# Each 512-column down matmul of an eight-core mixer and feed-forward kernel made as two of 256 columns

## The chip, the cores and the metric

The kernel runs on the eight cores of one Trainium2 chip. Every core runs the same program on its own two tiles of 128 rows of activations and on its own four heads of the mixer; nothing passes between the cores. The metric is the device time of one execution, in microseconds, of the slowest of the eight cores. Smaller is better. Profiles are of the slowest core of one profiled execution.

## The reference

The input x has the shape (8, 256, 512), so there are 2048 rows of 512 numbers, 256 on each core. Two residual parts follow each other:

```python
x = x + tanh(g_xattn[0]) * mixer(ctx, ctx, layernorm(x), ssm_kernel, D, 8)
x = x + tanh(g_ffn[0]) * ffn(layernorm(x))

def ffn(x):                                # six blocks
    for i in range(6):
        h = gelu(x @ W1[i].T + B1[i])      # 512 -> 2048, exact gelu
        x = h @ W2[i].T + B2[i] + x        # 2048 -> 512
        if i < 5:
            x = layernorm(x) * LN_G[i] + LN_B[i]
    return x
```

The mixer is a long convolution over products of context entries, weighted by the normalised x. The change lies in the second product of the feed-forward block, `h @ W2[i].T`, which the kernel calls "down"; the first is "up".

## The kernel before, in words

The 256 rows of a core are two tiles of 128, called A and B. The mixer comes first and takes about 50 us, then the six feed-forward layers follow. In a layer the hidden width of 2048 is cut into 16 tiles of 128 hidden units, with index t. `up(L, t, who)` computes hidden tile t, with hidden units on the partitions, for the rows of A, of B, or of both together. `down(L, t, X)` adds the share of hidden tile t to the outputs of tile X. The outputs of A stand in one PSUM bank and those of B in another (`ACC_BANKS`), 128 rows by 512 columns of fp32, which fills a bank of each partition. The accumulation runs over all 16 tiles t.

Most products work on numbers split in two: a number is held as a rounded high part and a low rest, both of type fp32r, and a product is the sum of three matmuls (high by high, high by low, low by high). So `down` is three matmuls at lines 581, 582 and 583. The stationary operand is a 128 by 128 piece of the hidden activations (`h_hi` or `h_lo`) and the moving operand is 512 columns of W2 (`w2_hi` or `w2_lo`). The combined `up` of both tiles is twelve matmuls at lines 566 to 568: four pieces of the contraction by three, with the stationary operand a 128 by 128 piece of W1 and the moving operand the 256 columns of the transposed activations (`xT_hi` or `xT_lo`). In each of the three-matmul groups the first two have the same stationary operand. The first hidden tiles of a layer, seven in the first and three in the others, are computed for A and for B apart, in plain fp32 from unsplit weights (line 554, four matmuls that the trace shows as eight records).

The order on TensorE is written out by hand in `steps(L)`: `up` of later tiles stands between `down` of earlier ones, the `down` of A follows its `up` by two tiles, and eight or more `down` of B stand at the end of the layer, where no `up` is left. The bank of A is finished there first: after `down(L, 15, A)` come six `down` of B, then the transposes of the next layer's normalised A (`turn`, line 532), then two more `down` of B, and then the next layer's `up` of A.

The other engines work around this. VectorE reads the finished sums (line 926), makes the layer norm (lines 930 to 940, with the reciprocal root on GpSimd at lines 777 and 778), and makes the low parts of the weights (`split_lo`, line 370) and most low parts of the hidden tiles (`hidden_lo`, line 385). ScalarE makes the gelu (lines 689 and 690) and the high parts of the weights (line 674). SyncE issues the loads of W1 and W2. Each `down` waits for the low part of its W2 piece and of its hidden tile, and signals `down_done` with its last matmul. VectorE's read of the finished sums waits for that, and so does ScalarE before it overwrites the W2 piece of the layer before.

Of the kernel before, what the change touches and what calls it, by code (L numbers as in the profile page):

```python
# [35 lines left out]
def mixer_mlp_kernel(nc, x, ctx_in, gates, taps, skip, w1, w2, bias1, bias2, gamma, beta, gamma_cols, beta_cols, out):  # L36
    NT, _, D = x.shape
    NL, NQ = w1.shape[0], w1.shape[1]
    HEADS = taps.shape[0]
    NH = 4 * NQ  # L40
# [80 lines left out]
    def cols(who):  # L121
        return slice(0, 2 * P) if who == BOTH else slice(who * P, (who + 1) * P)
# [35 lines left out]
    def lo_engine(L, t, who):  # L158
        return "pool" if who == A and (L == 0 or t > 0) else "dve"
# [21 lines left out]
    def unit_of(L, t, X):  # L181
        return (L, t, X) if t < plain(L) else (L, t, BOTH)

    with ExitStack() as ctx:
        def sb(name, shape, dt=F32, scope=ctx):
            return scope.enter_context(nc.sbuf_tensor(name, shape, dt))

        def sem(name):
            return ctx.enter_context(nc.semaphore(name))
# [8 lines left out]
        h_hi = sb("h_hi", [P, NH, 2 * P], F32R)  # L198
        h_lo = sb("h_lo", [P, NH, 2 * P], F32R)
# [44 lines left out]
        def w2_tile(which, t):  # L244
            part, at = w2_half(which, t)
            return part[:, at, :]
# [74 lines left out]
        down_done = sem("down_done")  # L321
# [51 lines left out]
        def wait_split(eng, item):  # L373
            eng.wait_ge(w_lo_ready[split_engine(item)], lo_no[item])
# [91 lines left out]
        def _(pe):  # L466
# [104 lines left out]
            def down(L, t, X):  # L571
                wait_split(pe, ("w2", L, t // 2))
                unit = unit_of(L, t, X)
                pe.wait_ge(h_ready[lo_engine(*unit)], h_no[unit])
                if L == 0 and t == 0:
                    if X == B:
                        pe.wait_ge(y_used, 4 * NT)
                acc = ps[:, ACC_BANKS[X], :]
                rows = cols(X)
                hi, lo = w2_tile("hi", t), w2_tile("lo", t)  # L580
                pe.matmul(acc, h_hi[:, t, rows], hi, start=(t == 0), stop=False)  # L581
                pe.matmul(acc, h_hi[:, t, rows], lo, start=False, stop=False)  # L582
                pe.matmul(acc, h_lo[:, t, rows], hi, start=False, stop=(t == NH - 1)).then_inc(down_done, 1)  # L583

            def keep_warm(count):

# [27 lines left out]
            for L in range(NL):  # L614
                for what, t, who in steps(L):
                    if what == "up":
                        up(L, t, who)
                    elif what == "down":
                        down(L, t, who)
                    elif what == "turn":  # L620
                        turn(t, who)
                    else:
                        turn_out(B)
# [463 lines left out]
```

## Time and profile before

| what | value |
|---|---|
| runs of the kernel before | 341.59, 342.21, 342.45 us (median 342.21) |
| the profiled execution, its own time | 341.98 us |
| its span, first to last instruction on the slowest core (core 4) | 339.0 us |
| spans of the eight cores | 336.1 to 339.0 us |
| TensorE matmuls: busy, share of span, records | 317.0 us, 94%, 1984 |
| TensorE weight loads: busy, share of span, records | 278.6 us, 82%, 1984 |
| VectorE, ScalarE, GpSimd busy | 237.4, 193.0, 104.8 us |
| HBM read | 56.70 MB |

The profiled execution's own time is about 3 us longer than its span, as the time also holds what lies around the first and the last instruction. A matmul and the weight load ahead of it are two records. The duration that stands with a matmul is that of one instruction from its start to its modelled end; matmuls overlap, so a row of matmuls advances by the distance from one start to the next, which is shorter than the duration. In what follows that distance is called the pitch.

### The profile page before, as it was taken

How to read it: one execution, taken by the hardware profiler on the slowest of the kernel's cores; microseconds unless marked ns; L12 is line 12 of the kernel's file. 1: busy time of each engine (PE TensorE's matmuls, PEld its weight loads, DVE VectorE, ACT ScalarE, POOL GpSimd, SP SyncE). 2: the span in 40 equal slices, each digit the busy share in tenths (PEclk: the TensorE clock that was granted, in tenths of full speed). 3: DMA queues.
4: the chain of work that ended last, by engine and by line, in shares of the span. 5: the costliest groups of instructions: out<-in, count | busy, mean ns of one | idle time of the engine just before them, and what ended most of it. 6: DMA issues, size and time to landing. Idle time of an engine off the chain costs nothing.

```text
span 339.0 us, 5455 instructions; the slowest of 8 cores (336.1 to 339.0 us)
## 1 busy us (share of the span) xinstructions
PE 317.0 (94%) x1984; PEld 278.6 (82%) x1984; DVE 237.4 (70%) x389; ACT 193.0 (57%) x380; POOL 104.8 (31%) x119
## 2 busy tenths in 40 slices
PE   5596867999999999999999999999999999998995
PEld 5374667989888899889999889998898998897984
DVE  3669997786467969369974579773599754799411
ACT  3056041687527959059884179781499750797420
POOL 3478473400019300048000084000390000794000
PEclk9599895999999999999999999999999999999999
DMA  7991003477951599703799205998137894065001
GB/s 146 308 261 70 1 0 124 132 228 263 262 204 29 208 276 309 260 7 126 249 296 338 80 10 207 257 326 241 49 126 245 270 313 135 0 219 155 2 0 62
DMA packets 11289, 57.56 MB, mean 170 GB/s; under 512 B 1792, under 2 KB 1792, under 8 KB 5120
## 3 DMA queue, kind: packets, MB, share of 16 engines
q1 hardware_dynamic: 11232, 57.22, 53.3%
q8 instruction: 16, 0.26, 0.3%
q0 software_dynamic: 32, 0.00, 0.3%
q14 instruction: 9, 0.07, 0.1%
HBM read 56.70 MB, written 0.52 MB: 169 GB/s over the span
## 4 chain that ended last, share of the span: by engine, by line
PE 81%; DVE 9%; DMA 4%; issue 2%; POOL 1%; ACT 1%; POOLq 0%; DVEq 0%
PE ps L581 13%; PE ps L583 12%; PE ps L582 12%; PE ps L554 10%; PE ps L566 10%; PE ps L567 9%; PE ps L568 9%; PE ps L508 3%; DMA skip_sb<-skip 3%; DVE summed L898 2%; DMA w_raw<-w 2%; PE ps L532 1%; DVE w_lo L370 1%; DVE prod L883 1%; DVE prod L886 1%
## 5 line engine op out<-in xcount | busy, mean ns | idle before, releaser
L566 PE MATMUL ps<-xT_hi,w_hi 128*128 128x256 f32 x296 | 82.6, 279 | 1.5 <-DVE w_lo L370 1.1
L567 PE MATMUL ps<-xT_lo,w_hi 128*128 128x256 f32 x296 | 82.0, 277 | 0.0
L568 PE MATMUL ps<-xT_hi,w_lo 128*128 128x256 f32 x296 | 82.0, 277 | 0.0
L689 ACT ACTIVATE h_hi<-ps,b 128x256 fp32r<-128x256 f32 (+1 forms) x118 | 51.8, 439 | 51.0 <-PE ps L568 28.4
L566 PEld LDWEIGHTS ps<-xT_hi,w_hi 128*128 128x128 f32 x296 | 55.6, 188 | 6.9 <-issue 3.9
L777 POOL TENSOR_SCALAR var_eps<-mv 128x1 f32<-128x1 f32 x12 | 3.5, 291 | 185.1 <-DVE mv L931 185.1
L370 DVE TENSOR_TENSOR w_lo<-w_raw,w_hi 128x1024 fp32r<-128x1024 f32 x40 | 55.2, 1381 | 6.7 <-ACT w_hi L674 6.0
L567 PEld LDWEIGHTS ps<-xT_lo,w_hi 128*128 128x128 f32 x296 | 55.7, 188 | 2.6
L568 PEld LDWEIGHTS ps<-xT_hi,w_lo 128*128 128x128 f32 x296 | 55.6, 188 | 0.0
L385 DVE TENSOR_TENSOR h_lo<-ps,h_hi 128x256 fp32r<-128x256 f32 (+1 forms) x101 | 37.9, 379 | 22.9 <-ACT ps L690 22.8
L554 PEld LDWEIGHTS ps<-xT_full,w_raw 128*128 128x128 f32 x352 | 43.3, 197 | 3.6 <-issue 1.7
L554 PE MATMUL ps<-xT_full,w_raw 128*128 128x128 f32 x352 | 44.4, 283 | 0.4 <-DVE prod L890 0.4
L674 ACT ACTIVATE w_hi<-w_raw 128x1024 fp32r<-128x1024 f32 x40 | 42.8, 1071 | 2.4 <-DMA w_raw<-w 2.4
L690 ACT ACTIVATE ps<-ps,b 128x256 f32<-128x256 f32 (+1 forms) x101 | 42.8, 423 | 0.0
L581 PE MATMUL ps<-w_hi_a,h_hi 128*128 128x512 f32 x96 | 40.5, 422 | 0.9 <-DVE h_lo L385 0.9
L581 PE MATMUL ps<-w_hi_b,h_hi 128*128 128x512 f32 x96 | 38.2, 398 | 0.0
L582 PE MATMUL ps<-w_lo_a,h_hi 128*128 128x512 f32 x96 | 38.2, 398 | 0.0
L583 PE MATMUL ps<-w_hi_a,h_lo 128*128 128x512 f32 x96 | 38.0, 396 | 0.0
L583 PE MATMUL ps<-w_hi_b,h_lo 128*128 128x512 f32 x96 | 37.8, 393 | 0.0
L582 PE MATMUL ps<-w_lo_b,h_hi 128*128 128x512 f32 x96 | 37.5, 391 | 0.0
L370 DVE TENSOR_TENSOR w_lo_b<-w_raw,w_hi_b 128x1024 fp32r<-128x1024 f32 x24 | 30.4, 1266 | 9.0 <-ACT w_hi_b L674 8.4
L370 DVE TENSOR_TENSOR w_lo_a<-w_raw,w_hi_a 128x1024 fp32r<-128x1024 f32 x22 | 31.4, 1429 | 4.1 <-ACT w_hi_a L674 3.7
(91 smaller groups left out, 463.7 us busy)
## 6 DMA issues: line engine op xcount, KB each, us to landing
w_raw<-w SPq DMA_DIRECT2D x48, 1024.0 KB, 7.7
vec_b<-bias SPq DMA_DIRECT2D x6, 256.0 KB, 11.6
vec_gamma<-gamma SPq DMA_DIRECT2D x5, 256.0 KB, 9.0
vec_beta<-beta SPq DMA_DIRECT2D x5, 256.0 KB, 9.6
lags<-taps SPq DMA_DIRECT2D x4, 256.0 KB, 8.4
ca<-ctx_in SPq DMA_DIRECT2D x2, 256.0 KB, 6.1
y<-x SPq DMA_DIRECT2D x2, 256.0 KB, 8.3
mixed_out<-base SPq DMA_DIRECT2D x2, 256.0 KB, 2.1
```

Of the source, the lines that this page charges most:

```text
L370: eng.tensor_tensor(flat(lo), flat(raw), flat(hi).bitcast(F32), ALU.subtract).then_inc(w_lo_ready[split_engine(item)], 1)
L385: eng.tensor_tensor(h_lo[:, t, c], full, h_hi[:, t, c].bitcast(F32), ALU.subtract).then_inc(h_ready[lo_engine(L, t, who)], 1)
L554: last = pe.matmul(ps[:, bank, 0:P], w1_raw[:, (t // 4) % 2, t % 4, c * P:(c + 1) * P], xT_full[:, c, cols(who)], start=(c == 0), stop=(c ...
L566: pe.matmul(acc_h, hi, xT_hi[:, c, :], start=(c == 0), stop=False)
L567: pe.matmul(acc_h, hi, xT_lo[:, c, :], start=False, stop=False)
L568: last = pe.matmul(acc_h, lo, xT_hi[:, c, :], start=False, stop=(c == LC - 1))
L581: pe.matmul(acc, h_hi[:, t, rows], hi, start=(t == 0), stop=False)
L582: pe.matmul(acc, h_hi[:, t, rows], lo, start=False, stop=False)
L583: pe.matmul(acc, h_lo[:, t, rows], hi, start=False, stop=(t == NH - 1)).then_inc(down_done, 1)
L674: act.activation(flat(hi), flat(raw), ACT.Copy).then_inc(w_hi_ready, 1)
L689: act.activation(h_hi[:, t, c], source, ACT.Gelu, bias=bias)
L690: act.activation(into, source, ACT.Gelu, bias=bias).then_inc(gelu_done, 1)
```

## The change

Every one of the three matmuls of a `down` is made twice, once for the first 256 columns of W2 and of the bank, and once for the last 256, with the same stationary operand. The six matmuls follow each other directly. Only the first matmul of the first half at t = 0 carries the start flag. The signal `down_done` goes with the last of the six. Everything else stays: the order of the steps, the waits ahead of a `down`, the number of products and all other engines' work.

```diff
                 hi, lo = w2_tile("hi", t), w2_tile("lo", t)
-                pe.matmul(acc, h_hi[:, t, rows], hi, start=(t == 0), stop=False)
-                pe.matmul(acc, h_hi[:, t, rows], lo, start=False, stop=False)
-                pe.matmul(acc, h_lo[:, t, rows], hi, start=False, stop=(t == NH - 1)).then_inc(down_done, 1)
+                for which, w in ((h_hi, hi), (h_hi, lo), (h_lo, hi)):
+                    for half in (slice(0, D // 2), slice(D // 2, D)):
+                        last = pe.matmul(acc[:, half], which[:, t, rows], w[:, half],
+                                         start=(t == 0 and which is h_hi and w is hi and half.start == 0),
+                                         stop=(t == NH - 1 and which is h_lo and half.stop == D))
+                last.then_inc(down_done, 1)
```

## Rows read from the trace of the kernel before

**Rows 1.** The page: span, busy time by engine, granted TensorE clock in 40 slices.
```profile
span 339.0 us, 5455 instructions; the slowest of 8 cores (336.1 to 339.0 us)
...
PE 317.0 (94%) x1984; PEld 278.6 (82%) x1984; DVE 237.4 (70%) x389; ACT 193.0 (57%) x380; POOL 104.8 (31%) x119
...
PEclk9599895999999999999999999999999999999999
```

**Rows 2.** The page's chain that ended last, by engine and by line.
```profile
PE 81%; DVE 9%; DMA 4%; issue 2%; POOL 1%; ACT 1%; POOLq 0%; DVEq 0%
PE ps L581 13%; PE ps L583 12%; PE ps L582 12%; PE ps L554 10%; PE ps L566 10%; PE ps L567 9%; PE ps L568 9%; PE ps L508 3%; DMA skip_sb<-skip 3%; DVE summed L898 2%; DMA w_raw<-w 2%; PE ps L532 1%; DVE w_lo L370 1%; DVE prod L883 1%; DVE prod L886 1%
```

**Rows 3.** Groups by line, PE: count, then busy us, mean ns, idle before.
```profile
L566 PE MATMUL ps<-xT_hi,w_hi 128*128 128x256 f32 x296 | 82.6, 279 | 1.5 <-DVE w_lo L370 1.1
...
L581 PE MATMUL ps<-w_hi_a,h_hi 128*128 128x512 f32 x96 | 40.5, 422 | 0.9 <-DVE h_lo L385 0.9
L581 PE MATMUL ps<-w_hi_b,h_hi 128*128 128x512 f32 x96 | 38.2, 398 | 0.0
```

**Rows 4.** Windows of one layer each: busy us (count) by engine, clock, DMA.
```profile
core 4: us, PE busy (x) PEld busy (x) DVE busy (x) ACT busy (x) POOL busy (x), PEclk, DMA share, GB/s
...
147.00:194.00 47.00, 46.92 (x311) 41.80 (x311) 33.97 (x53) 30.65 (x59) 11.70 (x11) 1.00 0.59 196
```

**Rows 5.** Timeline of PE, start and duration in us: a down at half clock.
```profile
55.83 0.63 PE L582 MATMUL ps<-w_lo_a,h_hi 128*128 128x512 f32 x1
56.25 0.63 PE L583 MATMUL ps<-w_hi_a,h_lo 128*128 128x512 f32 x1
56.68 1.53 PE L554 MATMUL ps<-xT_full,w_raw 128*128 128x128 f32 x8
...
55.00:57.00 2.00, 2.00 (x8) 1.71 (x8) 1.71 (x3) 0.63 (x2) 1.19 (x2) 0.50 0.00 0
```

**Rows 6.** Timeline of PE, downs of B, first and last of 18.
```profile
187.49 0.39 PE L581 MATMUL ps<-w_hi_b,h_hi 128*128 128x512 f32 x1
...
191.38 0.40 PE L583 MATMUL ps<-w_hi_b,h_lo 128*128 128x512 f32 x1
```

**Rows 7.** Timeline of PE, one down of A between two ups.
```profile
158.20 0.40 PE L581 MATMUL ps<-w_hi_a,h_hi 128*128 128x512 f32 x1
158.43 0.40 PE L582 MATMUL ps<-w_lo_a,h_hi 128*128 128x512 f32 x1
158.66 0.39 PE L583 MATMUL ps<-w_hi_a,h_lo 128*128 128x512 f32 x1
158.90 0.28 PE L566 MATMUL ps<-xT_hi,w_hi 128*128 128x256 f32 x1
```

**Rows 8.** Timeline of PE, up matmuls, first and last of 18 (steady).
```profile
156.16 0.28 PE L566 MATMUL ps<-xT_hi,w_hi 128*128 128x256 f32 x1
...
158.08 0.28 PE L568 MATMUL ps<-xT_hi,w_lo 128*128 128x256 f32 x1
```

**Rows 9.** Timeline of PE, up of tile 9, first, last, next.
```profile
121.09 0.28 PE L566 MATMUL ps<-xT_hi,w_hi 128*128 128x256 f32 x1
...
122.39 0.28 PE L568 MATMUL ps<-xT_hi,w_lo 128*128 128x256 f32 x1
122.50 0.40 PE L581 MATMUL ps<-w_hi_a,h_hi 128*128 128x512 f32 x1
```

**Rows 10.** Timeline of PE and weight loads (PEld), up matmuls and their loads.
```profile
203.00 0.28 PE L568 MATMUL ps<-xT_hi,w_lo 128*128 128x256 f32 x1
203.00 0.19 PEld L566 LDWEIGHTS ps<-xT_hi,w_hi 128*128 128x128 f32 x1
203.11 0.28 PE L566 MATMUL ps<-xT_hi,w_hi 128*128 128x256 f32 x1
203.11 0.19 PEld L567 LDWEIGHTS ps<-xT_lo,w_hi 128*128 128x128 f32 x1
203.22 0.28 PE L567 MATMUL ps<-xT_lo,w_hi 128*128 128x256 f32 x1
203.23 0.19 PEld L568 LDWEIGHTS ps<-xT_hi,w_lo 128*128 128x128 f32 x1
```

**Rows 11.** Timeline around the transposes of the next layer's A.
```profile
187.69 0.69 DVE L926 TENSOR_TENSOR base<-ps,base 128x512 f32<-128x512 f32 x1 [2.20 <-PE ps L583]
...
190.95 0.55 DVE L940 TENSOR_SCALAR xn<-base,mv,ln 128x512 f32<-128x512 f32 x1
...
191.55 0.42 PEld L532 LDWEIGHTS ps<-ident,xn 128*128 128x128 f32 x4 [0.21 <-DVE xn L940]
191.61 0.60 PE L532 MATMUL ps<-ident,xn 128*128 128x128 f32 x4
```

**Rows 12.** Timeline ahead of up of tile 6, one of the middle layers.
```profile
160.72 0.39 PE L583 MATMUL ps<-w_hi_a,h_lo 128*128 128x512 f32 x1
161.19 0.36 PE L566 MATMUL ps<-xT_hi,w_hi 128*128 128x256 f32 x1
...
159.26 1.78 DVE L370 TENSOR_TENSOR w_lo<-w_raw,w_hi 128x1024 fp32r<-128x1024 f32 x1
```

**Rows 13.** Chain of waits in time, first layer, and in the last layer.
```profile
65.73 5.79 DMA w_raw<-w
71.54 1.07 ACT w_hi L674
72.64 1.24 DVE w_lo L370
...
303.70 2.24 DVE w_lo_b L370
305.94 0.33 DVE h_lo L385
306.27 1.31 DVE w_lo L370
```

## The prediction

> **What bounds the kernel now.** I read the page first: matmuls keep TensorE busy for 94% of the span, and the granted clock is full but for a few slices ahead of the feed-forward layers [rows 1]. The chain that ended last then says whether this busy engine also sets the end: 81% of it is TensorE, and the three down lines 581 to 583 alone are 37% [rows 2]. The groups by line give the counts: two groups of 96 at line 581, so 192 downs of three matmuls, 576 in all [rows 3]. The window of one middle layer shows no room: matmuls cover 46.92 of 47.00 us at full clock, VectorE has 33.97 us of work and ScalarE 30.65 [rows 4]. So a change in the pitch of the down matmuls moves the end, except where TensorE comes early to something that it must wait for. These places I looked up in the timeline, and they turn out to matter.
>
> **The pitch of 512 columns.** At half clock (0.50) a matmul of 512 columns advances by 56.25 - 55.83 = 0.42 and 56.68 - 56.25 = 0.43 us, or 425 ns from 55.83 to 56.68 [rows 5]. At full clock half of that, 213 ns, would be the streaming alone. The downs need more, and there are two rhythms. In the run of 18 at the end of a layer it is (191.38 - 187.49) / 17 = 228.8 ns [rows 6]. In a down between two ups it is (158.90 - 158.20) / 3 = 233.3 ns [rows 7]. Both occur all over the layers, about as often, so I take 231.0 ns: 213 of streaming and 18 on top. A down costs 693 ns.
>
> **The pitch of 256 columns.** The trace has it, in another place: the ups of both tiles stream 256 columns per matmul, also in fp32r, each with its own weight load of 128 columns. Undisturbed, 18 of them from 156.16 to the start of the down at 158.20 advance by 2.04 / 18 = 113.3 ns each [rows 7, 8]. There is a slower rhythm too: the twelve matmuls of tile 9 take 122.50 - 121.09 = 1.41 us, 117.5 each [rows 9]. By the timelines of all 74 such ups about one matmul in five runs in the slower one, which puts the mean at 113.3 + 0.2 x 4.2 = 114.1 ns.
>
> **What the change adds and removes.** It removes 576 matmuls of 512 columns and makes 1,152 of 256, with 576 weight loads more. No wait is added: the waits still stand ahead of the first matmul of a down, the signal with the last. The added loads look dangerous, as each has a duration of 0.19 us, more than the pitch. But the ups show that this is no bound: load and matmul start together every 0.11 us, and the loads overlap each other [rows 10]. The ups also load the same stationary operand twice running (lines 566 and 567) at the same pitch as a new one, so the repeated loads of the change gain nothing and lose nothing [rows 10]. Instruction supply keeps that pace there as well. If this cover were gone, the loads would set the pitch at 190 ns and a down would cost 1,140 in place of 693, but no stretch of ups shows it.
>
> So the price per down is 6 x p in place of 693 ns, where p is the pitch of 256 columns when W2 is streamed past the hidden tile. The trace does not show that combination. The bounds are the two rhythms of the ups: at 113.3 a down costs 680, a gain of 13 ns; at 117.5 it costs 705, a loss of 12. Break-even is 115.5. I take the middle of the undisturbed pitch and the mean of the ups, 113.7 ns, as the changed stream is of the ups' kind nearly throughout: 682 ns, a gain of 11 ns per down.
>
> The Trainium skill has a rule that speaks against the change ("TensorE: Matmul & The Clock Gate", section "Back-to-back issue gap"): in isolation the gap is the columns over 2.4 GHz plus about 2.5 ns per matmul. By it I estimate 109 ns for 256 columns and 216 for 512, so that two halves cost 2.5 ns more than one whole and the change loses 576 x 2.5 = 1.4 us. The rows differ from it in both sizes: 6 ns more per matmul at 256, 13 to 17 more at 512, and the wide one is the worse [rows 6, 7, 8].
>
> **How much of it reaches the end.** Where TensorE waits soon after, a gain only lengthens the wait.
>
> First, the transposes of the next layer's A. VectorE starts its chain on the finished A at 187.69 and ends xn at 190.95 + 0.55 = 191.50; the weight load of the transposes starts at 191.55, after a wait of 0.21 us, and the first transpose at 191.61 [rows 11]. The down before it starts at 191.38 [rows 6], and with its 0.23 us the transpose could have begun at 191.61 as well. So the six downs of B take just as long as the norm chain beside them, and this place has no slack: faster downs wait for xn. That takes 6 downs in each of five layers, 30, out of the sum. A slower down is paid in full here, though.
>
> Second, the start of a layer. In a middle layer VectorE ends a weight split at 159.26 + 1.78 = 161.04, and the up of tile 6 that needs it starts at 161.19, after a down whose last matmul starts at 160.72: 0.47 in place of 0.23 us, a wait of 0.24 [rows 12]. The six downs of the layer before that point hide behind this VectorE chain, in four layers 24. In the last layer the chain runs over VectorE's splits until 307.58, and eight downs lie before it [rows 13]. In the first layer it runs over a load of W1, a split of ScalarE and one of VectorE until 73.88 [rows 13]; five downs of B lie beside it, and the first two of A lie ahead of the mixer's last wait or at half clock, where halves gain nothing [rows 5]. That is 24 + 8 + 7 = 39.
>
> There remain 192 - 30 - 39 = 123 downs that count: 123 x 11 ns = 1.35 us; from the bounds, 123 x 13 = 1.6 us at 113.3 and 123 x (693 - 6 x 114.1) = 123 x 8.4 = 1.0 us at 114.1. I forecast 1.3 us. Against the profiled execution's own 341.98 that is 340.7; its time lies 0.23 under the median of the runs, so for the median I say 342.21 - 1.3 = 340.9 us.
>
> **The rivals.** (1) *The excess goes with the columns.* If the 18 ns on top of streaming belong to W2's 512 columns (where they lie, what else reads there), the halves carry 9 each, p is 115.5 and nothing moves: 342.2 us. For it: the downs with W2's upper tiles and those with its lower ones often differ in rhythm. Against it: both rhythms occur with both. I count as this case every p from 114.1 to about 116.5.
>
> (2) *The excess goes with the instruction*, the side of a slowdown. The two rhythms of the downs and those of the ups lie the same 4.2 to 4.5 ns per matmul apart whatever the width [rows 6, 7, 8, 9], as a price of a load that meets a running stream would. If each half pays it, p is 117.5; 12 ns more per down, in 123 + 30 = 153 downs (only the waits at a layer's start take some up), give 1.8 us: 344.0. It decides from p above 116.5, that is if over three in four of the new matmuls run in the slow rhythm. Against it: only one in five of the ups do. The skill's rule named above lands on this side too, by a smaller price.
>
> (3) *The whole stream settles.* With nearly all matmuls of one width the ups' slow rhythm may go too, as it begins right after a down: 888 x 0.2 x 4.2 = 0.75 us more, with the downs at 113.3: 342.21 - 1.6 - 0.75 = 339.9.
>
> **How the numbers follow.** The forecast (p from 113.3 to 114.1) has 0.40, the first rival 0.30, the second 0.22, the third 0.08. A measurement of this kernel can tell about 0.3%, 1.0 us, from no change. The forecast's lower edge is just at that, so a part of it, 0.05, counts as no change; a part of the first rival, 0.01, falls each on the slow side and on the fast side. That gives faster 0.44, same 0.33, slower 0.23. The forecast's own range is 340.6 to 341.2. The range over the cases reaches from the third rival, 339.8, to just under the second, 343.8, leaving out half of the second and little below.
>
> **What would show it.** The new line should have 1,152 records and a pitch near 113 to 114 ns; in the run of six downs ahead of the transposes 36 of them should take about 4.1 us, with the load of the transposes waiting about 0.05 to 0.08 us longer than 0.21 us. The wait ahead of tile 6 should grow by a similar amount. From a layer's first down to the next layer's, the time should fall by about 20 x 11 ns = 0.2 us. A pitch at or above 115.5 in the new matmuls would make the prediction wrong at its price; a shorter pitch with no shorter layer would make it wrong at the waits, as more of the downs would then be covered than I counted.

## The result, and the profile after

The changed kernel takes 346.21 us (median of 4 runs, 345.68 to 347.26) against 342.22 (341.59 to 342.45) for the kernel before on the same chip: a ratio of 1.0107, 95% interval 1.0076 to 1.0139. It is slower by 4.0 us at the medians, 3.7 by the ratio. Forecast were 340.9 us and a range that ends at 343.8. In some executions cores are granted a lower clock, or the time lies well above the kernel's fastest; such times are left out of everything that follows, so some kernels have only one or two times and no interval, and e3's trace, which is of such an execution, is read only in its stretches at full clock.

The page of the changed kernel, against [rows 1 to 3]: span and busy time, the granted clock, the chain that ended last by engine and by line, and five groups (count, busy us, mean ns of one, idle us before).

```profile
span 345.5 us, 6607 instructions; the slowest of 8 cores (340.1 to 345.5 us)
...
PE 323.3 (94%) x2560; PEld 313.5 (91%) x2560; DVE 236.9 (69%) x389; ACT 193.6 (56%) x380; POOL 104.0 (30%) x119
...
PEclk9589896999999999999999999999999999999999
...
PE 81%; DVE 9%; DMA 5%; issue 2%; POOL 1%; ACT 1%; POOLq 0%; DVEq 0%
...
L566 PE MATMUL ps<-xT_hi,w_hi 128*128 128x256 f32 x296 | 83.3, 282 | 0.5 <-DVE w_lo L370 0.5
...
L583 PE MATMUL ps<-w_hi_a,h_hi 128*128 128x256 f32 x192 | 41.5, 298 | 0.6 <-DVE h_lo L385 0.6
...
L583 PE MATMUL ps<-w_lo_a,h_hi 128*128 128x256 f32 x192 | 38.8, 284 | 0.0
...
L583 PE MATMUL ps<-w_hi_b,h_hi 128*128 128x256 f32 x192 | 38.6, 282 | 0.0
...
L583 PE MATMUL ps<-w_lo_b,h_hi 128*128 128x256 f32 x192 | 38.1, 279 | 0.0
```

The frame stands: six down groups of 192, so 1,152 records, the same clock, the same 81% of TensorE on the chain. VectorE and ScalarE have the work they had. TensorE has 323.3 us in place of 317.0, at the same 94%: it is the matmuls that became slower, not the waits. The ups at line 566, which the change doesn't touch, went from 279 to 282 ns too [rows 3]. The two parts of W2 differ, 284 against 279 ns.

The window of a middle layer, against [rows 4], has TensorE busy all through: 47.00 of 47.00 us (columns as there).

```profile
core 2: us, PE busy (x) PEld busy (x) DVE busy (x) ACT busy (x) POOL busy (x), PEclk, DMA share, GB/s
151.50:198.50 47.00, 47.00 (x400) 46.68 (x399) 33.25 (x52) 30.61 (x59) 11.72 (x11) 1.00 0.59 197
```

The timeline of the same core holds what answers to [rows 6, 7, 11, 12]: start and duration in us; "x2" is a line for two records in a row.

```profile
152.87 0.48 PE L583 MATMUL ps<-w_hi_a,h_hi 128*128 128x256 f32 x2
...
163.07 1.78 DVE L370 TENSOR_TENSOR w_lo<-w_raw,w_hi 128x1024 fp32r<-128x1024 f32 x1
...
164.63 0.40 PE L583 MATMUL ps<-w_hi_a,h_lo 128*128 128x256 f32 x2
...
165.00 0.36 PE L566 MATMUL ps<-xT_hi,w_hi 128*128 128x256 f32 x1
...
167.16 0.28 PE L566 MATMUL ps<-xT_hi,w_hi 128*128 128x256 f32 x1
...
168.57 0.40 PE L583 MATMUL ps<-w_hi_a,h_hi 128*128 128x256 f32 x2
...
169.29 0.28 PE L566 MATMUL ps<-xT_hi,w_hi 128*128 128x256 f32 x1
...
191.91 0.40 PE L583 MATMUL ps<-w_hi_b,h_hi 128*128 128x256 f32 x2
...
195.38 0.55 DVE L943 TENSOR_SCALAR xn<-base,mv,ln 128x512 f32<-128x512 f32 x1
...
195.91 0.40 PE L583 MATMUL ps<-w_hi_b,h_lo 128*128 128x256 f32 x2
196.04 0.46 PEld L532 LDWEIGHTS ps<-ident,xn 128*128 128x128 f32 x4
196.14 0.60 PE L532 MATMUL ps<-ident,xn 128*128 128x128 f32 x4
...
200.59 0.48 PE L583 MATMUL ps<-w_hi_a,h_hi 128*128 128x256 f32 x2
```

- A down of part a (tiles 0 to 7 of W2) takes 169.29 - 168.57 = 0.72 us for six matmuls, 120 ns each; before, 0.70 for three [rows 7].
- The twelve ups ahead of it advance by (168.57 - 167.16) / 12 = 117.5 ns, where [rows 7, 8] had 113.3.
- The 36 matmuls of the six downs ahead of the transposes take 196.14 - 191.91 = 4.23 us. xn ends at 195.93, before the last of them is through, and the load at 196.04 waits for nothing; before, it waited 0.21 us [rows 11].
- Ahead of tile 6 the split ends at 164.85 and the up starts at 165.00. The last two downs start at 164.63 and take about 0.24, so the wait is about 0.13 us, where it was 0.24 [rows 12].
- From a layer's first down to the next layer's pass 200.59 - 152.87 = 47.72 us. The same two downs of before were 46.96 apart: 0.76 us more in a layer.

Means over all pairs of neighbouring matmuls, start to start without the waits, are worked out from the traces, and given so from here on. Downs of part a went from 232.4 for 512 columns to 119.45 for 256, of part b (tiles 8 to 15) from 229.8 to 117.4, the ups from 114.4 to 117.1. They are good to about 0.15 ns, as other choices of the pairs show. Over all downs, two new matmuls take 236.8 ns (118.4 each) where one took 231.0. That makes 576 x 5.8 = 3.3 us of the downs, and 888 x 2.7 = 2.4 us of the ups, together 5.7. The waits between these matmuls (what a distance between two starts has above a usual pitch) fell from 7.4 to 6.2 us on the mean of the eight cores, 0.9 of it where an up follows a down of A, as ahead of tile 6. That leaves 4.5 us, and the spans of the eight cores in the same two executions grew by 4.2 on the mean (337.5 to 341.8).

### The profile page after: what moved, and what is told of

Its sections match the earlier page's. It is cut to its first block, busy times and chain, and to the rows that moved or that the text cites. A ratio compares the mean times of both kernels' runs of the same rounds, so it can differ in the third digit from the quotient of the medians.

```text
span 345.5 us, 6607 instructions; the slowest of 8 cores (340.1 to 345.5 us)
## 1 busy us (share of the span) xinstructions
PE 323.3 (94%) x2560; PEld 313.5 (91%) x2560; DVE 236.9 (69%) x389; ACT 193.6 (56%) x380; POOL 104.0 (30%) x119
## 4 chain that ended last, share of the span: by engine, by line
PE 81%; DVE 9%; DMA 5%; issue 2%; POOL 1%; ACT 1%; POOLq 0%; DVEq 0%
PE ps L583 38%; PE ps L554 10%; PE ps L566 10%; PE ps L567 9%; PE ps L568 9%; DMA skip_sb<-skip 3%; PE ps L508 3%; DVE summed L901 2%; DMA w_raw<-w 2%; PE ps L532 1%; DVE w_lo L370 1%; DVE prod L886 1%; DVE prod L889 1%; DVE mixT L912 1%; DVE w_lo_b L370 1%
## 5 line engine op out<-in xcount | busy, mean ns | idle before, releaser
L568 PE MATMUL ps<-xT_hi,w_lo 128*128 128x256 f32 x296 | 82.9, 280 | 0.0
L566 PEld LDWEIGHTS ps<-xT_hi,w_hi 128*128 128x128 f32 x296 | 56.4, 190 | 1.2 <-issue 0.9
L583 PE MATMUL ps<-w_hi_a,h_hi 128*128 128x256 f32 x192 | 41.5, 298 | 0.6 <-DVE h_lo L385 0.6
L583 PE MATMUL ps<-w_lo_a,h_hi 128*128 128x256 f32 x192 | 38.8, 284 | 0.0
L583 PE MATMUL ps<-w_hi_a,h_lo 128*128 128x256 f32 x192 | 38.7, 283 | 0.0
L583 PE MATMUL ps<-w_hi_b,h_hi 128*128 128x256 f32 x192 | 38.6, 282 | 0.0
L583 PE MATMUL ps<-w_lo_b,h_hi 128*128 128x256 f32 x192 | 38.1, 279 | 0.0
L583 PE MATMUL ps<-w_hi_b,h_lo 128*128 128x256 f32 x192 | 38.0, 279 | 0.0
```

Of the source, the lines that this page charges most:

```text
L566: pe.matmul(acc_h, hi, xT_hi[:, c, :], start=(c == 0), stop=False)
L568: last = pe.matmul(acc_h, lo, xT_hi[:, c, :], start=False, stop=(c == LC - 1))
L583: last = pe.matmul(acc[:, half], which[:, t, rows], w[:, half], start=(t == 0 and which is h_hi and w is hi and half.start == 0), stop=(t ...
```

## The experiments

Theories went in with names. P: two matmuls in a row with the same stationary tile cost more. R: the region where a part of W2 lies is slow in itself. A: what counts is where the moving and the stationary tensor start relative to each other. S: two rhythms are stable, and a stream stays in the one it has (in the expectations of e5, e11 and e12 more narrowly: long rows of 256 columns settle in the slow one).

**Table of all kernels.** Starts are bytes modulo 256 in a partition, as the tensors are allocated; every slice of a tensor steps by a multiple of 256, so each operand has one place, and hi and lo share it. W2 and xT are the moving operands, the hidden tile h and W1 the stationary ones. Pitches are means in ns. To "meet" means from here on that a moving tensor and its stationary one start at the same place modulo 128 bytes.

| kernel | xT | W1 | h | W2a | W2b | downs a | downs b | ups | time us (ratio, interval) |
|---|---|---|---|---|---|---|---|---|---|
| before, whole | 128 | 192 | 128 | 128 | 192 | 232.4 | 229.8 | 114.4 | 342.22 |
| after, halves | 128 | 192 | 128 | 128 | 192 | 119.45 | 117.4 | 117.1 | 346.21 (1.0107, 1.0076 to 1.0139) |
| e1, halves, other order | 128 | 192 | 128 | 128 | 192 | 119.46 | 117.4 | 117.1 | 345.11 |
| e2, halves | 128 | 64 | 192 | 128 | 64 | 114.8 | 118.8 | 114.7 | 342.46 |
| e3, halves | 0 | 64 | 0 | 192 | 64 | 117 | 118 | 118 | 344.58 |
| e4, whole | 0 | 64 | 0 | 192 | 64 | 230.8 | 229.4 | 114.7 | 341.13, 343.62 |
| e5, halves | 128 | 192 | 192 | 128 | 128 | 115.4 to 116.2 | 116.1 to 116.5 | 115.3 to 116.2 | 343.43 (1.0004, 0.9974 to 1.0034) |
| e6, whole | 128 | 192 | 192 | 128 | 128 | 232.5 | 232.7 | 116.1 | 343.56 (1.0017, 0.9992 to 1.0043) |
| e8, whole | 128 | 0 | 128 | 128 | 192 | 232.1 | 233.4 | 119.1 | 345.63 |
| e9, halves | 128 | 64 | 192 | 128 | 128 | 114.3 | 113.7 | 114.0 | 339.22 (0.9929, 0.9907 to 0.9951) |
| e10, whole | 128 | 64 | 192 | 128 | 128 | 232.5 | 232.9 | 117.7 | 344.43 (1.0073, 1.0053 to 1.0093) |
| e11, b halved | 128 | 192 | 128 | 128 | 192 | 232.15 | 116.9 | 115.0 | 342.58 |
| e12, a halved | 128 | 192 | 128 | 128 | 192 | 119.25 | 232.7 | 116.9 | 344.26 |

The kernel before ran at a median of 341.77 us beside e1 to e4, 343.00 beside e5, e6 and e8, and 341.97 beside e9 to e12; each time is to be read against that.

**e1: the order of the halves.** All three passes of one half, then of the other, so that the stationary tile no longer repeats in every pair.

```
-                for which, w in ((h_hi, hi), (h_hi, lo), (h_lo, hi)):
-                    for half in (slice(0, D // 2), slice(D // 2, D)):
+                for half in (slice(0, D // 2), slice(D // 2, D)):
+                    for which, w in ((h_hi, hi), (h_hi, lo), (h_lo, hi)):
```

Expected: 

> The changed kernel with the six matmuls of a down in another order: all three products into the first half of the bank, then all three into the second. No stationary piece is now loaded four times running, and the bank's halves no longer take turns; the order of loads is that of an up. Theory P (the pair is to blame: the same hidden piece loaded twice for two halves that take turns): the pitch of the down matmuls falls from 118.4 ns to 113 to 114, and the ups' from 117 to about 114; the time falls to about 341. Theory A (addresses: TensorE's read of W2 and its read of the hidden piece meet where both tensors start at the same place within 128 bytes, as W2's tiles 0 to 7 and the hidden tiles do, and the slow rhythm then stays on through what follows): nothing changes, 120 ns in the downs of tiles 0 to 7, 118 in most others, time 346 within 1.5.

Measured: 345.11 us in one run, and the same pitches within 0.02 ns. Its groups in the page have the durations of the changed kernel, parts a and b 284 and 279 ns:

```profile
L583 PE MATMUL ps<-w_lo_a,h_hi 128*128 128x256 f32 x192 | 54.5, 284 | 0.0
...
L583 PE MATMUL ps<-w_lo_b,h_hi 128*128 128x256 f32 x192 | 53.5, 279 | 0.0
```

(The busy sums are larger than in the changed kernel because neighbouring matmuls are now of different groups, so their overlap is no longer merged within one.) The order doesn't matter; theory P fell.

**e2: the hidden tile 64 bytes on.** On the changed kernel, a gap of 64 bytes ahead of the hidden tensors and one behind them. This also moves W2b and W1.

```
+        pad_before = sb("pad_before", [P, 16])
         h_hi = sb(...)
...
+        pad_behind = sb("pad_behind", [P, 16])
         h_full = ...
```

Expected: 

> The changed kernel with the two hidden tensors moved up by 64 bytes in each partition, so that they now start at the same place within 128 bytes as W2's tiles 8 to 15 and no longer as W2's tiles 0 to 7. Theory A (addresses): the 120 ns rhythm moves from the downs of tiles 0 to 7, which go to 113 to 118 by what ran before them, to those of tiles 8 to 15; the time stays near 346. Theory R (the region: W2's lower part is slow wherever it starts within 128 bytes) and theory P (the pair): the downs of tiles 0 to 7 stay at 120 and those of tiles 8 to 15 at about 118.

Measured: 342.46 us in one run. The timeline of one core, first a down of part a and then one of part b:

```profile
170.17 0.39 PE L585 MATMUL ps<-w_hi_a,h_hi 128*128 128x256 f32 x2
...
170.85 0.28 PE L568 MATMUL ps<-xT_hi,w_hi 128*128 128x256 f32 x1
...
174.98 0.40 PE L585 MATMUL ps<-w_hi_b,h_hi 128*128 128x256 f32 x2
...
175.69 0.28 PE L568 MATMUL ps<-xT_hi,w_hi 128*128 128x256 f32 x1
```

Now part a takes 0.68 us (113.3 ns each), part b 0.71 (118.3). The parts have changed roles: the slow one is that whose start, modulo 128, is now the start of the hidden tile (64 and 192 for part b; before, 128 and 128 for part a). Part a lies where it lay, so a slow region (R) is out, and A stands. The ups came back from 117.1 to 114.7. The time that A expected, near 346, was missed by 3.5 us, as the ups were not slow beside part b as they had been beside part a.

**e3 and e4: W2's part a 64 bytes on**, by the same two gaps ahead of and behind W2a; e3 with halves, e4 with whole matmuls.

```
+        pad_before = sb("pad_before", [P, 16])
         w2_hi_a, w2_lo_a = ...
+        pad_behind = sb("pad_behind", [P, 16])
         xT_full = ...
```

Expected of e3: 

> The changed kernel with W2's tiles 0 to 7 moved up by 64 bytes in each partition, so that no part of W2 starts at the same place within 128 bytes as the hidden tensors. Theory A (addresses): all downs and all ups run at 113 to 114 ns; with 576 x 2 x 4.7 ns less in the downs and 880 x 3 in the ups the matmuls save up to 8 us against the changed kernel, of which waits take back some: 339.5 to 341.5 us, ratio to the kernel before 0.992 to 0.998. Theories R and P: no change, 346 us, ratio 1.008 to 1.014.

Expected of e4: 

> The kernel before (512 columns) with W2's tiles 0 to 7 moved up by 64 bytes. Theory A (addresses): the downs' slow rhythm of 233 ns goes, 229 in all, and the ups run at 113.3 nearly throughout in place of 114.4: up to 576 x 2 + 880 x 1 = 2 us of matmuls less, time 340.5 to 341.5, ratio 0.995 to 0.998. Theories R and P: no change, ratio 1.000 within 0.002.

Measured: e3 takes 344.58 us in one run, 3 us above what A expected and at the lower end of what R and P did. Part a is at 117, better than 119.45, but all the rest stays at 117 to 118, though neither W2 part starts where the hidden tile does. So A, as it was put, doesn't predict a fast stream. That fits S, but e3 is weak evidence, as it is read from a part of its trace. There is a second reading, not tested by itself: xT and the hidden tile both start at 0 in e3, and both W2 parts and W1 at 64 modulo 128, so a moving tensor still meets the stationary one that is loaded next wherever an up follows a down or a down an up. In e4 the wide matmuls moved by 1.6 ns at most and the ups stayed at 114.7, so A's 229 and 113.3 were missed; its two times lie on both sides of the kernel before.

**e5 and e6: nothing meets.** Gaps so that no moving tensor starts, modulo 128, where a stationary one does, also not where ups and downs follow each other; e5 with halves, e6 with whole matmuls.

```
+        pad_before = sb("pad_before", [P, 16])      # ahead of h_hi
+        pad_behind = sb("pad_behind", [P, 32])      # ahead of h_full
+        pad_w1 = sb("pad_w1", [P, 16])              # ahead of w1_hi, w1_lo
```

Expected of e5: 

> The changed kernel with gaps between tensors so that every moving operand of the fp32r matmuls (transposed activations, both parts of W2) starts at 128 within 256 bytes and every stationary one (hidden tensors, W1's pieces) at 192: nothing meets within an up, within a down, or where one follows the other. Theory A (addresses): downs and ups all run at 113.3 to 114 ns but for a few matmuls behind a wait; 1,152 x 4.7 + 880 x 3 ns = 8 us of matmul time less than the changed kernel, of which the waits at the layers' starts and ahead of the transposes take back a third or so: 339 to 341, ratio to the kernel before 0.990 to 0.997. Theory S (256-column matmuls in so long a row settle in the slow rhythm by themselves, wherever the operands lie, and the better time with the hidden tensors moved was luck of the rhythm): 117 to 118 ns, ratio 1.004 to 1.012.

Expected of e6: 

> The kernel before (512 columns) with the same gaps. Theory A (addresses): downs at 226 to 229 ns in place of 231, ups at 113.3 to 114, ratio to the kernel before 0.993 to 0.998; the kernel with halves is then faster than this one by at most 1.5 us, or the same, as 2 x 113.3 is 227. Theory S: no change, ratio 0.998 to 1.002.

Measured: both equal to the kernel before within their intervals. That is between the two expectations of e5 and what S expected of e6. The means of e5, 115.3 to 116.5, hide two rhythms: of 531 rows of twelve ups without a wait, on all eight cores, 273 advance by 113.2 to 113.7 ns and 258 by 117.8, and none by anything between. The timeline of one core around tile 6's wait:

```profile
159.86 0.28 PE L569 MATMUL ps<-xT_hi,w_hi 128*128 128x256 f32 x1
...
161.22 0.39 PE L586 MATMUL ps<-w_hi_a,h_hi 128*128 128x256 f32 x2
...
161.67 0.39 PE L586 MATMUL ps<-w_hi_a,h_lo 128*128 128x256 f32 x2
162.19 0.36 PE L569 MATMUL ps<-xT_hi,w_hi 128*128 128x256 f32 x1
...
163.67 0.40 PE L586 MATMUL ps<-w_hi_a,h_hi 128*128 128x256 f32 x2
...
164.38 0.28 PE L569 MATMUL ps<-xT_hi,w_hi 128*128 128x256 f32 x1
```

Ahead of the wait twelve ups take 161.22 - 159.86 = 1.36 us, 113.3 ns each. The two downs at 161.67 take 0.23, the next up could start at 161.90 and starts at 162.19. Behind that stall a down takes 164.38 - 163.67 = 0.71 us, 118 ns each, and the stream stays at 117.7 for the rest of the layer. The same instructions from the same places run at either pitch. That is S as defined above, and not that every long row settles slow. The slow 119 to 120 that part a had is gone: A.

**e8: the unsplit kernel, made to meet.** On the kernel before, one gap of 64 bytes ahead of W1, so that xT (128) and W1 (0) agree modulo 128.

```
+        pad_w1 = sb("pad_w1", [P, 16])
         w1_hi, w1_lo = ...
```

Expected: 

> The kernel before (512 columns, nothing of the change) with W1's high and low pieces alone moved up by 64 bytes, so that they start at the same place within 128 bytes as the transposed activations that stream past them in the ups. Theory A (addresses): the ups of both tiles go from 114.4 to 119 to 120 ns, about 4 us more, time 345 to 347, with the downs near 231. Theory S: ups and time unchanged.

Measured: 345.63 us in one run, 2.6 over the kernel before beside it. In the timeline the twelve ups of a tile take 171.82 - 170.38 = 1.44 us, 120 ns each; in the page's group their mean duration is 282 ns.

```profile
170.38 0.28 PE L567 MATMUL ps<-xT_hi,w_hi 128*128 128x256 f32 x1
...
171.82 0.40 PE L582 MATMUL ps<-w_hi_a,h_hi 128*128 128x512 f32 x1
```

```profile
L568 PE MATMUL ps<-xT_lo,w_hi 128*128 128x256 f32 x296 | 83.5, 282 | 0.0
```

The ups went from 114.4 to 119.1 with no instruction changed, as A expected: a slowing of the size that part a has can be switched on without splitting anything.

**e9 and e10: nothing meets, W1 128 bytes further.** As e5 and e6, but for one number.

```
-        pad_w1 = sb("pad_w1", [P, 16])
+        pad_w1 = sb("pad_w1", [P, 48])
```

Expected of e9: 

> The changed kernel with gaps so that both parts of W2 and the transposed activations start at 128 within 256 bytes, the hidden tensors at 192 and W1's pieces at 64: the places at which, with the hidden tensors moved alone, the ups and the downs of tiles 0 to 7 fell back to 113 by themselves. Theory A (the places decide which rhythm a stream falls into, and the change of place between an up and a down lets it fall back): downs and ups at 114 to 115 on the mean, 1.2 to 2 us less than with all stationary operands at 192; ratio to the kernel before 0.992 to 0.998. Theory S (either rhythm, once entered, stays until a wait, wherever the operands lie): 115.5 to 117.5, ratio 0.999 to 1.008.

Expected of e10: 

> The kernel before (512 columns) with the same gaps. Theory A: ups at 114 to 115; downs 229 to 232; ratio 0.996 to 1.001; the kernel with halves and these gaps is faster than this one by 0.5 to 1.5 us. Theory S: ratio 0.998 to 1.003 and no difference to the halves.

Measured: e9 takes 339.22 us (lowest 338.76), ratio 0.9929 (0.9907 to 0.9951), as A expected; it beats both kernels. e10, with whole matmuls at the same places, takes 344.43, ratio 1.0073. Neither theory foresaw that: A had its ups at 114 to 115, and they run at 117.7. So here the halves win by 1.4% (0.9929 / 1.0073 = 0.986), where at the places of e5 and e6 the two are equal. The page of e9, and then a group of e10's ups:

```profile
span 337.4 us, 6607 instructions; the slowest of 8 cores (332.8 to 337.4 us)
...
PE 315.6 (94%) x2560; PEld 305.3 (90%) x2560; DVE 238.6 (71%) x389; ACT 192.5 (57%) x380; POOL 104.2 (31%) x119
...
L570 PE MATMUL ps<-xT_lo,w_hi 128*128 128x256 f32 x296 | 81.9, 277 | 0.0
...
L586 PE MATMUL ps<-w_hi_b,h_lo 128*128 128x256 f32 x192 | 37.4, 276 | 0.0
```

```profile
L570 PE MATMUL ps<-xT_lo,w_hi 128*128 128x256 f32 x296 | 82.7, 280 | 0.0
```

e9 is also the cleanest test of A. Of the five places in the table it differs from e2 in one alone, that of W2b (128 in place of 64), so that part b no longer meets the hidden tile: part b goes from 118.8 to 113.7 ns, while part a and the ups move by less than 1 ns.

The weight loads (PEld) are as busy as in the slow kernel, 90 against 91%, so their number isn't what slows it. Around tile 6's wait, in the timeline of the same core:

```profile
161.03 0.35 PE L569 MATMUL ps<-xT_hi,w_hi 128*128 128x256 f32 x1
...
162.51 0.40 PE L586 MATMUL ps<-w_hi_a,h_hi 128*128 128x256 f32 x2
...
163.21 0.28 PE L569 MATMUL ps<-xT_hi,w_hi 128*128 128x256 f32 x1
...
164.57 0.39 PE L586 MATMUL ps<-w_hi_a,h_hi 128*128 128x256 f32 x2
```

The wait is 0.17 us here, shorter than in e5. The up behind it runs slow: its other eleven matmuls advance by 117.7 ns. But within the next down (162.51 to 163.21, 0.70 us) the stream falls back, and the next twelve ups take 1.36 us again. In e5 it didn't fall back. At the turn to the next layer, on another core:

```profile
186.51 0.39 PE L586 MATMUL ps<-w_hi_b,h_hi 128*128 128x256 f32 x2
...
189.98 0.55 DVE L946 TENSOR_SCALAR xn<-base,mv,ln 128x512 f32<-128x512 f32 x1
...
190.36 0.39 PE L586 MATMUL ps<-w_hi_b,h_lo 128*128 128x256 f32 x2
190.58 0.42 PEld L535 LDWEIGHTS ps<-ident,xn 128*128 128x128 f32 x4
190.59 0.65 PE L535 MATMUL ps<-ident,xn 128*128 128x128 f32 x4
```

Here the 36 matmuls of the six downs take 4.08 us, and the transposes' load comes 0.05 us behind the end of xn at 190.53: the norm chain is level with them again, as it was before [rows 11]. It does not hold the transposes up: they start 0.23 us behind the start of the last two matmuls, which take that long.

**e11 and e12: half of the change each.** On the changed kernel, only part b (e11) or only part a (e12) is halved; no place is moved.

```
+                cuts = (slice(0, D // 2), slice(D // 2, D)) if t >= NH // 2 else (slice(0, D),)
...
-                    for half in (slice(0, D // 2), slice(D // 2, D)):
+                    for half in cuts:
```

In e12 the condition is `t < NH // 2`.

Expected of e11: 

> The changed kernel with only the downs of tiles 8 to 15 made in halves; those of tiles 0 to 7, whose W2 starts at the same place within 128 bytes as the hidden tensors, stay at 512 columns. No gaps. Theory A: nothing is pushed into the slow rhythm by halves that meet, so the ups stay near 114.5 and the halves of tiles 8 to 15 run at 114 to 116 in place of 117.4; time within 1 us of the kernel before. Theory S: any long row of 256 columns settles slow: ups 116 to 117, halves 117.4, time about 344.

Expected of e12: 

> The changed kernel with only the downs of tiles 0 to 7 made in halves. No gaps. Theory A: these run at 119 to 120, the ups behind them at 116 to 117, the 512-column downs at 229 to 232: nearly the whole loss of the change, time 344.5 to 346. Theory S: half of the loss, about 344, and ups no slower than with the upper halves.

Measured, one run each: e11 342.58 us, e12 344.26, beside 341.97. The groups of e11, then of e12:

```profile
L567 PE MATMUL ps<-xT_lo,w_hi 128*128 128x256 f32 x296 | 82.3, 278 | 0.0
...
L584 PE MATMUL ps<-w_lo_b,h_hi 128*128 128x256 f32 x192 | 38.0, 279 | 0.0
```

```profile
L567 PE MATMUL ps<-xT_lo,w_hi 128*128 128x256 f32 x296 | 83.0, 280 | 0.0
...
L584 PE MATMUL ps<-w_lo_a,h_hi 128*128 128x256 f32 x192 | 38.8, 283 | 0.0
```

Part a, which meets the hidden tile, runs at 119.25 even with nothing else halved. It takes the ups to 116.9, and the wide part b from 229.8 to 232.7 with it. Part b alone costs little: 116.9 for itself, 0.6 ns for the ups. So of the change's 3.7 to 4.0 us part a alone brings 2.3 and part b alone 0.6; what is missing is no more than single runs of one kernel differ by. S had the two kernels alike, and they are not. A had e12 at 344.5 at least and part b of e11 at 114 to 116, and missed both by a little.

**Taken together.** (1) In all five cases where a moving tensor of 256 columns meets its stationary one (part a in the changed kernel, e1 and e12, part b in e2, the ups in e8), its mean pitch is 118.8 to 119.5. In the others it is about 118 at most. The single rows, over all cores, say the same more sharply: of the downs that meet, no six matmuls without a wait run below 118.3 ns each, and of e8's ups no twelve below 118.1; of those that don't meet, rows at 113.2 to 113.5 occur in every kernel whose trace was read whole, except among e10's ups. e2 takes the slowing from part a, and e9 from part b, so it is shown for the downs at these places. For the ups e8 is the only case, and that W1 slows them at 0 by itself is not excluded. (2) Without a meeting two pitches occur, about 113.3 and 117.7, and a stream keeps the one it has until a wait or another pair of tensors comes; this is read from e5 and e9 and was not switched by itself. (3) Open is what in the engine makes the two rhythms, and why the stream falls back with W1 at 64 (e9) and not at 192 (e5), where no start agrees with another modulo 128 in either. Why the ups beside the wide matmuls of e10 run at 117.7, when e9's at the same places run at 114.0, is open too.

## Why the prediction was wrong

**Bound and counts: right.** TensorE's stream sets the end, 1,152 records came, the additional loads are no bound (90% busy in the fastest kernel), no wait was added.

**The pitch of the new matmuls: the step that failed.** I took 113.7 ns from the bounds 113.3 and 117.5, "as the changed stream is of the ups' kind nearly throughout". It measured 118.4, outside both bounds. The argument took width and type as the kind; where the two operands lie was left out. A hint was in the trace. I dismissed the first rival's place argument because "both rhythms occur with both" parts of W2, yet the means were 232.4 for part a and 229.8 for part b. Part a, with its start equal to the hidden tile's, is the one that came out at 119.45. And the ups' own rhythms were a state that the stream is in, not a property of ups: counting one in five of them as slow (by the mean of 114.4 it was nearer one in four) said nothing of a stream with other neighbours.

The rule of the Trainium skill ("TensorE: Matmul & The Clock Gate", section "Back-to-back issue gap"), a fixed price of about 2.5 ns per matmul in isolation, had the sign right. (Against its 109 ns the rows at 256 columns are 4 to 8 ns more, at 113.3 and 117.5, and not the 6 that the prediction gives; nothing was worked out from that.) But 256 columns with the same loads ran at 113.3 and at 117.7 in one layer of e5, and at 118.8 to 119.5 on the mean where they meet; these runs show no fixed price. Another page of the Trainium skill ("SBUF — State Buffer", section "Who interferes with whom") has TensorE's reads of the moving operand and of the weights on two independent ports. In e8, though, moving only the weights by 64 bytes slowed the ups by 4.7 ns; here the measurement decides.

**The ups: not priced.** The sum held the ups at their pitch, and only the third rival moved them, to the better. They went from 114.4 to 117.1, 2.4 of the 5.7 us that the pitches make. Halves that meet set the rhythm in which the ups go on: with part a alone the ups are at 116.9 (e12), with part b alone at 115.0 (e11).

**The waits: right as places.** I wrote that a slower down "is paid in full" at the transposes: their load waits for nothing now. At tile 6 the wait shrank from 0.24 to 0.13 us, taking up some of the loss, as the second rival said. Where the pitch did fall, in e9, the downs and the norm chain end together ahead of the transposes; the longer wait that was forecast there did not come, as the 36 matmuls at 113.3 ns still take the 4.08 us that the chain leaves them.

**The rivals.** The second, at p = 117.5 and 344.0 us, is the side on which it ended. It was too small by 0.9 ns per down matmul, 1,152 x 0.9 = 1.0 us, and by the ups. Its mechanism, a price of the instruction, isn't it: at e9's places the instructions cost 113.7 to 114.3. What the forecast and the third rival (339.9) described is there, at other places: e9, 339.22 us with about 114 in both streams.

## What to carry to other kernels

A pitch read from one stream isn't yet the price of another of the same shape and type: compare also where the two operands start in their partitions, and what rhythm the stream comes from. When a change of TensorE's tiling disappoints, shift one tensor by 64 bytes before giving it up. Here a few gaps turned 1.1% slower into 0.7% faster, while with whole matmuls the same gaps cost 0.7%; so places and tiling are tried together.

## What the runs showed of the hardware

- fp32r matmuls of 256 columns with a load of 128 columns each have two stable pitches at full clock, 113.3 and 117.7 ns. Behind a stall of about 0.3 us a stream went on at the other pitch for the rest of a layer (e5).
- Where the moving and the stationary tensor start at the same place modulo 128 bytes, such matmuls are at 118.8 to 119.5 ns on the mean. Shifting one of them by 64 bytes takes this away (part a in e2, part b from e2 to e9), and shifting W1 by 64 bytes brings it to ups that were at 114.4 (e8).
- Matmuls of 512 columns move by only 229.4 to 233.4 ns over all places tried, but what follows them moves with the places: ups of 114.7 in e4, 117.7 in e10.
